# Quantiser signs by chunk, weights in four transfers, and a written-out order of work in a fused attention kernel

**Profile.** How to read it: one execution, slowest core, us unless ns; L and a number is a source line. 1 busy time by engine, 2 the same in 40 slices (tenths; PEclk the granted TensorE clock), 3 DMA queues, 4 the chain that set the end, 5 groups by cost and what they waited for, 6 DMA issues and landing times.

```text
span 361.0 us, 6441 instructions
## 1 busy us (share of the span) xinstructions
PE 336.4 (93%) x2048; PEld 153.7 (43%) x2048; DVE 265.1 (73%) x756; ACT 202.2 (56%) x282; POOL 77.6 (21%) x127
## 2 busy tenths in 40 slices
PE   1999998996999999999999999999999999999973
PEld 0555756553344453444434343333334333434331
DVE  1799989788447988989897998888988968310016
ACT  3563524028456566356466475666657577989710
POOL 3014432022223123212202002203030040321411
PEclk9999996996589999999999999999999999999998
DMA  7703055002203222202200200402104010000003
GB/s 258 251 29 116 3 92 83 6 12 110 45 2 56 44 50 47 49 2 47 45 1 5 44 5 0 87 22 65 42 31 77 2 62 2 5 1 2 0 2 116
DMA packets 11919, 17.32 MB, mean 48 GB/s; under 512 B 2352, under 2 KB 4144, under 8 KB 11888
## 3 DMA queue, kind: packets, MB, share of 16 engines
q1 hardware_dynamic: 10544, 16.26, 19.1%
q10 hardware_dynamic: 1344, 0.66, 0.6%
HBM read 8.26 MB, written 2.36 MB: 29 GB/s over the span
## 4 chain that ended last, share of the span: by engine, by line
PE 79%; DVE 8%; issue 5%; DMA 3%; ACT 2%; SPq 1%; POOL 1%; POOLq 0%; DVEq 0%; ACTq 0%
PE bank L951 19%; PE bank L935 16%; PE bank L916 12%; PE bank L968 9%; PE bank L884 9%; PE bank L995 6%; DMA w_qkv<-L_attn_Wv 2%; PE bank L959 2%; DVE bank L784 2%; PE bank L905 2%; DVE m_neg L779 1%; PE bank L983 1%; DVE shift L718 1%; DMA qst<-q_high 1%; SPq L532 1%
## 5 line engine op out<-in xcount | busy, mean ns | idle before, releaser
L678 ACT ACTIVATE probs<-bank 128x1024 f32<-128x1024 f32 (+2 forms) x160 | 147.1, 940 | 78.9 <-PE bank L935 78.5
L784 DVE CUSTOM_DVE_ANT_0 bank<-bank,causal 128x128 f32<-128x128 f32 (+3 forms) x256 | 118.5, 521 | 31.2 <-PE bank L916 30.7
L779 DVE TENSOR_REDUCE m_neg<-bank 128x2 f32<-128x1024 f32 x64 | 77.2, 1222 | 10.7 <-PE bank L916 10.3
L951 PE MATMUL bank<-probs,v_all 128*32 128x512 f32 (+3 forms) x768 | 81.5, 509 | 0.1
L935 PE MATMUL bank<-qst,kst 50*128 50x512 f32 (+3 forms) x384 | 73.5, 420 | 2.9 <-DVE m_neg L779 1.4
L607 POOL TENSOR_SCALAR_AFFINE_SELECT probs<-probs 128x512 f32<-128x512 f32 x64 | 40.6, 637 | 134.1 <-ACT probs L678 133.7
L935 PEld LDWEIGHTS bank<-qst,kst 50*128 50x128 f32 x384 | 34.4, 190 | 80.5 <-issue 79.7
L916 PE MATMUL bank<-kst,qst 48*128 48x512 f32 (+3 forms) x384 | 65.3, 385 | 2.9 <-ACT kst L669 1.2
L884 PE MATMUL bank<-w_qkv,xnT 128*128 128x256 f32 (+1 forms) x128 | 49.1, 518 | 1.8 <-DMA w_qkv<-L_attn_Wv 1.8
L916 PEld LDWEIGHTS bank<-kst,qst 48*128 48x128 f32 x384 | 35.7, 192 | 29.4 <-issue 25.9
L968 PE MATMUL bank<-w_linT,xnT 128*128 128x512 f32 x64 | 36.5, 661 | 0.0
(11 more groups left out here) (63 smaller groups left out, 217.4 us busy)
## 6 DMA issues: line engine op xcount, KB each, us to landing
x_ring<-L_attn_x SPq DMA_DIRECT2D x16, 256.0 KB, 3.1
qst<-q_high SPq DMA_DIRECT2D x64, 64.0 KB, 2.3
qst<-q_low SPq DMA_DIRECT2D x32, 64.0 KB, 2.3
out<-x_ring SPq DMA_DIRECT2D x8, 256.0 KB, 2.1
w_qkv<-L_attn_Wq SPq DMA_DIRECT2D x1, 1024.0 KB, 7.2
probs<-L_ffn_weight SPq DMA_DIRECT2D x1, 1024.0 KB, 10.5
w_qkv<-L_attn_Wo SPq DMA_DIRECT2D x1, 1024.0 KB, 5.1
qst<-m_home SPq DMA_DIRECT2D x32, 8.0 KB
```

Source lines behind the costliest of these rows:

```text
L678: act.activation(to, pair_view(b, p, w), ACT.Exp, scale=SM_SCALE).then_inc(exp_done, 1)
L779: dve.tensor_reduce(to, pair_view(b, p, w), AX.X, ALU.max, negate=True).then_inc(max_taken, 1)
L784: last = dve.tensor_tensor_reduce(scores, scores, causal[:, W - w:W], -1.0, -LOWEST, ALU.add, ALU.min, accum_out=to[:, i, r:r + 1])
L951: last = pe.matmul(bank[j * 2 * HD:(j + 1) * 2 * HD, ACC_BANK, W - w:W], v_all[:, g, kt, :], probs[:, r % PROBS, j, W - w:W], start=(kt == ...
```

**Old kernel.**

| | before |
|---|---|
| median of 3 runs (lowest to highest) | 366.68 us (363.25 to 367.0) |
| profiled execution, its own time / span | 363.1 / 361.0 us |
| TensorE busy | 336.4 us (93%) |
| VectorE busy | 265.1 us (73%) |
| ScalarE busy | 202.2 us (56%) |
| GpSimd busy | 77.6 us (21%) |
| mean granted TensorE clock | 0.962 |

**Reference program.**

```python
xn = (x - mean(x)) / sqrt(var(x) + 1e-5)
q, k, v = xn @ Wq, xn @ Wk, xn @ Wv            # 32, 8 and 8 heads of 16
q, k = rope(q), rope(k)
s = softmax(causal(q @ k.T / 4)) @ v @ Wo
scale = max(mean(abs(group)), 1e-8)            # groups of 128 columns of weight
w_q = scale * (+1 if group/scale > 0.5, -1 if group/scale < -0.5, else 0)
out = x + s * silu(xn @ w_q.T)
```

**Modification.** The first weights come in four transfers of 128 rows with a semaphore each, and a tile's projections go chunk by chunk (q, then k and v, of one chunk). The signs are two instructions for a chunk in place of eight; the scale is multiplied in by GpSimd afterwards. The maxima are turned by a transpose in place of a product with the identity. The lists of steps, and the PSUM unit that a step takes, are written out as strings of letters in place of the model's result.

```diff
-ARRIVALS = {("x", 0): 3.6, ("x", 1): 7.0, ("x", 2): 9.0, ("x", 3): 11.0, ("w", 0): 8.5, ("weight", 0): 14.0}
...
-ORDERS, HOMES, PLANNED = plan()
+LETTERS = {
+    "PE": {"x": "x_turn", "p": "project", "q": "q_turn", "k": "k_turn", "w": "w_turn", "M": "max",
+           "S": "score", "V": "value", "r": "rows", "b": "back", "l": "linear", "m": "merge", "o": "out"},
...
+ORDER = {
+    "PE": "xpppppppxppxppppxppppxpppxppqpppxppkxppqpppkqppppqkppppppkpppMMpppqkMMMwMkMMMqppppMMrpwpMMpppwpppMMr"
+          "pqpppkwMSMqSMSMSVSSMVrSMlSMSlMSVVSMMllSMMVVrMSbSVVSMSlSMMlMSlMlMMVrSVSbMSVVrSMSVSMbVMMSVVSkMSbSMSVr"
...
+def in_order():
+
+    orders = {}
+    for engine, kinds in sequences().items():
+        ahead = {kind: iter(x) for kind, x in kinds.items()}
+        orders[engine] = [(kind, *next(ahead[kind])) for kind in map(LETTERS[engine].get, ORDER[engine])]
+        assert not any(list(x) for x in ahead.values())
+    takers = [x for x in orders["PE"] if x[0] in UNIT_KINDS and (x[0] != "project" or x[2] == 0)]
+    return orders, dict(zip(takers, map(int, UNIT), strict=True))
+
+ORDERS, HOMES = in_order()
...
+        def by_block(w, c):
+            return w[:, c, :].rearrange("p (n k) -> p n k", k=QUANT)
+        def over_blocks(scale, c):
+            return scale[:, c * NQ:(c + 1) * NQ].unsqueeze(2).broadcast_to([P, NQ, QUANT])
...
-            sp.dma_start(w_qkv[:, :, 0:D], wq.rearrange("(c p) n -> p c n", p=P)).then_inc(wqkv_in, 16)
+            for c in range(DC):
+                sp.dma_start(w_qkv[:, c, 0:D], wq[c * P:(c + 1) * P, :]).then_inc(wqkv_in[c], 16)
...
             def quantise(c):
-                pool.wait_ge(signs_done, NQ * (c + 1))
-                pool.tensor_tensor(w_lin[:, c, :], w_pos, w_neg, ALU.subtract).then_inc(quant_done, 1)
+                pool.wait_ge(signs_done, c + 1)
+                pool.tensor_tensor(w_pos[:, c, :], w_pos[:, c, :], w_neg[:, c, :], ALU.subtract).then_inc(sign_done, 1)
+                pool.wait_ge(sign_done, c + 1)
+                pool.tensor_tensor(by_block(w_lin, c), by_block(w_pos, c), over_blocks(q_scale, c), ALU.mult).then_inc(quant_done, 1)
...
-            for w, lo, hi in ((wk, D, QK), (wv, QK, QKV)):
-                act.dma_start(w_qkv[:, :, lo:hi], w.rearrange("(c p) n -> p c n", p=P)).then_inc(wqkv_in, 16)
+            for c in range(DC):
+                for w, lo, hi in ((wk, D, QK), (wv, QK, QKV)):
+                    act.dma_start(w_qkv[:, c, lo:hi], w[c * P:(c + 1) * P, :]).then_inc(wqkv_in[c], 16)
...
-            def signs(c, i):
+            def signs(c):
                 dve.wait_ge(quant_step, 4)
-                wait(dve, quant_done, c)
-                n, cols = c * NQ + i, slice(i * QUANT, (i + 1) * QUANT)
-                dve.tensor_scalar(w_pos[:, cols], w_lin[:, c, cols], q_above[:, n:n + 1], q_scale[:, n:n + 1],
-                                  ALU.is_gt, ALU.mult)
-                dve.tensor_scalar(w_neg[:, cols], w_lin[:, c, cols], q_below[:, n:n + 1], q_scale[:, n:n + 1],
-                                  ALU.is_lt, ALU.mult).then_inc(signs_done, 1)
+                dve.tensor_tensor(by_block(w_pos, c), by_block(w_lin, c), over_blocks(q_above, c), ALU.is_gt)
+                dve.tensor_tensor(by_block(w_neg, c), by_block(w_lin, c), over_blocks(q_below, c),
+                                  ALU.is_lt).then_inc(signs_done, 1)
...
             def project(t, i):
                 if i == 0:
                     pe.wait_ge(x_copied, t + 1)
-                    pe.wait_ge(wqkv_in, 48)
                     unit_free("project", t, i)
-                c, b = i % DC, unit_banks("project", t, 0)
-                lo, hi, dst = ((0, D, b), (D, QKV, b + 1))[i // DC]
+                c, b = i // 2, unit_banks("project", t, 0)
+                if t == 0 and i % 2 == 0:
+                    pe.wait_ge(wqkv_in[c], 48)
+                lo, hi, dst = ((0, D, b), (D, QKV, b + 1))[i % 2]
...
-                pe.matmul(bank[0:SPAN * HG * 2, MISC_BANK, 0:P], parts, ident_r[:, :], start=True,
-                          stop=True).then_inc(row_turned, 1)
+                pe.transpose(bank[0:SPAN * HG * 2, MISC_BANK, 0:P], parts.bitcast(F32), ident[:, :]).then_inc(row_turned, 1)
```

More of the change, by code:

```diff
@@ L100, in blocks_needed @@
     return max(need) + 1
-ARRIVALS = {("x", 0): 3.6, ("x", 1): 7.0, ("x", 2): 9.0, ("x", 3): 11.0, ("w", 0): 8.5, ("weight", 0): 14.0}
[L108 to L218, removed]
-    add("SP", "w_fetch", (), 0.5, [("PE", "project", NT - 1, 2 * DC - 1)])
-    for k, (t, lo, hi) in enumerate(PARTS):
-        if k < SPAN:
-            add("SP", "x_again", (t,), 0.5, [("ACT", "normalise", NT - 1)])
-        elif k < TAIL:
-            add("SP", "x_again", (t,), 0.5, [("SP", "write", FULL_TILES[t % SPAN])])
-        if k < SPAN or k >= TAIL:
-            add("SP", "write", (t,), 0.5, [("POOL" if k < TAIL else "DVE", "add", k)])
-        misc = "misc" if k < TAIL else None
-        copied = [("ACT", "merge", k - 2)] if k >= TAIL + 2 else []
-        add("PE", "merge", (k,), 0.107 * (hi - lo), [("DVE", "back", blocks_needed(k) - 1)] + copied, misc, [("ACT", "merge", k)])
-        used = [("PE", "out", k - 2, PARTS[k - 2][2] - 1)] if k >= 2 else []
-        add("ACT", "merge", (k,), 0.6, [("PE", "merge", k)] + used)
-        for c in range(lo, hi):
-            add("PE", "out", (k, c), 0.854, [("ACT", "merge", k), ("SP", "w_fetch")], misc if c == lo else None, [("DVE", "finish", k)])
-        adder = "POOL" if k < TAIL else "DVE"
-        old = [("POOL" if k - 2 < TAIL else "DVE", "add", k - 2)] if k >= 2 else []
-        add("DVE", "finish", (k,), 0.7, [("PE", "out", k, hi - 1)] + old)
-        again = [("SP", "x_again", t)] + [("POOL", "add", TAIL - 1)] * (k >= TAIL)
-        add(adder, "add", (k,), 1.3 if k < TAIL else 0.7, [("DVE", "finish", k)] + again)
-    return steps
@@ L242, in plan @@
-def plan():
-    steps = all_steps()
-    ahead = {e: {kind: list(reversed(x)) for kind, x in kinds.items()} for e, kinds in steps.items()}
-    reading = {kind: {x[0]: x[1] for x in steps[e][kind]} for kind, e in FED.items()}
-    orders = {e: [] for e in steps}
-    until = {e: 0.0 for e in steps}
-    known, homes, held = dict(ARRIVALS), {}, []
-    free = {"unit": list(range(UNITS)), "misc": [0]}
-    fed = {kind: [] for kind in FED}
-    tiles, last, now, times = "full", None, 0.0, set(ARRIVALS.values())
-    def come(facts):
-        return all(known.get(f, 1e9) <= now for f in facts)
-    def turn(kind, args, takes):
-        key = TURNS_FOR["PE"][kind] + CHANGE * (TILES.get(kind, "full") != tiles)
-        if kind in FED:
-            fed[kind] = [x for x in fed[kind] if x[1] not in known]
-            left = max(0.0, until[FED[kind]] - now) + sum(x[0] for x in fed[kind])
-            key += SLOPE[kind] * left - HURRY[kind] * (left < SHORT[kind])
-        elif kind in ("linear", "out", "project") and not takes:
-            key -= GO_ON
-        elif kind == "value":
-            more = ahead["PE"]["value"][-2:-1]
-            key -= AFTER_ROUND * (last == "value") + MORE_ROUNDS * any(come(x[2]) for x in more)
-        if kind in FIRST and args[0] < SPAN:
-            key += AT_FIRST + FIRST.index(kind)
-        return key
-    while any(x for kinds in ahead.values() for x in kinds.values()):
-        for h in [h for h in held if come(h[2])]:
-            free[h[0]].append(h[1])
-            held.remove(h)
-        started = False
-        for e in steps:
-            if until[e] > now + 1e-9:
-                continue
-            best = None
-            for kind, rank in TURNS_FOR[e].items():
-                if not ahead[e][kind]:
-                    continue
-                args, cost, needs, takes, frees = ahead[e][kind][-1]
-                if (takes and not free[takes]) or not come(needs):
-                    continue
-                key = turn(kind, args, takes) if e == "PE" else rank
-                if best is None or key < best[0]:
-                    best = (key, kind)
-            if best is None:
-                continue
-            kind = best[1]
-            args, cost, needs, takes, frees = ahead[e][kind].pop()
-            step, begin, hop = (kind, *args), now, HOP + LANDING.get(kind, 0.0) * (e == "SP")
-            if takes:
-                homes[step] = free[takes].pop(0)
-                held.append((takes, homes[step], frees))
-            if e == "PE":
-                ready, split, hop = max([known[f] for f in needs], default=0.0), TILES.get(kind, "full"), PE_HOP
-                if split != tiles:
-                    begin = max(until[e] + DRAIN, now) + LEAD[split]
-                else:
-                    begin = max(until[e], ready + LEAD[split], now + LEAD[split] * (now - until[e] > 1e-6))
-                tiles, last = split, kind
-                if kind in FED:
-                    fed[kind].append((reading[kind][args], (FED[kind], *step)))
-            orders[e].append(step)
-            until[e] = begin + cost
```

(128 more changed lines are left out.)

**Outcome.** Change in run time: -3.3%.

The changed kernel takes 353.65 us (median of 4 runs, 351.65 to 356.39) against 366.71 us: a ratio of 0.967 with a 95% interval of 0.957 to 0.977. The ratios further down leave out four executions that lie far above the others of their kernel (361.63 us of the order alone, 369.67 us with the small products of 128 rows, 449.9 and 452.44 us at a mean granted clock of 0.65 with those of 64 rows), so they can differ a little from the quotient of the medians beside them.

The account below looks back on a forecast made before the run. TensorE, busy 93% of the span, was taken as the bound, so only its idle time and lowered-clock time could go; 3 + 2 + 7 = 12 us off the median of 366.7 gave 355 us, range 346 to 365.

Parts of the forecast that it names:

- clock term: Four 9 us stretches, mostly in the first third: some 7 of 11.3 us of clock not granted to TensorE come back.
- nothing in the order helps TensorE as such: Written-out order of all engines: searched without the lowered clock, nothing in it keeps TensorE busy as such; no size given.
- VectorE's relief: Signs on VectorE, which feeds TensorE too slowly early on: 5.5 us in place of 13.2, 7.7 us less work.
- idle term: TensorE's idle time of 4.3 us in two early stretches, where VectorE feeds too slowly, falls by about 3 us.
- the two stretches that the forecast named: Two 9 us windows where TensorE idles 1.35 and 2.96 us while VectorE is busy 8.60 and 7.61 us.
- weights term: At the start: four chunks let first projections begin while the rest lands; with accumulation interleaved, about 2 us saved.
- The second way for the time to come out: New order stalls on unforeseen waits and the clock falls once more: 8 us lost, about 371 us; slower given 0.08.

Follow-up runs that it names:

- the small products of 128 rows: The changed kernel with 49 small products of 128 rows set between score steps, 98 more changes of array shape; ratio 0.994 (0.992 to 0.997).
- those of 64 rows: The changed kernel with 49 small products of 64 rows set between score steps, no more changes of array shape; ratio 0.976 (0.972 to 0.980).

**Why the time came out as predicted, and why the reasons were partly wrong.**

The forecast was 355 us, range 346 to 365, from three terms: 7 us of clock, 3 us of idle time, 2 us from the weights. Measured: 353.65 us. That the sum came out is in part luck: the idle and weights terms did not come, the clock term came only in part, and a gain that the forecast put at nothing took their place.

The main cause of the gain is the written-out order of the engines' work. The order alone, with the signs, the transfers, the projections and the row turn as before, took 357.62 us against 364.3 (ratio 0.979, 0.973 to 0.985); all the rest of the change in the old order took 368.19 us, 1% more than before. The step of the forecast that failed is that nothing in the order helps TensorE as such, so that the gain would come from VectorE's relief by way of idle time and clock. The order alone gained 6 to 10 us at the same mean clock: 354.23 us for 363.65 to 364.3 at 0.975, 357.35 and 357.9 us for 363.45 and 364.42 at 0.962. TensorE was busy 327.6 us in place of 336.4, with its idle time unchanged (24.9 and 24.6 us).

- **Fewer changes of array shape: a part of that, by estimate.** TensorE's list changes between the full array, halves of its rows and quarters of its columns 292 times in place of 341. With small products of the other shape added, a change cost 0.068 us; with 14 pairs of gate and output products taken apart in the new order (28 changes more), 0.52 us went on four changes in one stretch, 0.13 each, and the kernel took 357.7 us instead of 353.65. So 49 changes are worth an estimated 3 to 6 us, worked out from these two prices. The model that makes the old lists charges for such changes (its constants DRAIN and LEAD), so the forecast could have counted them. TensorEngine Tiling (Array Packing) of the Trainium skill, in Key Properties, says that a change of the tiling mode drains the engine; that a change has a price agrees with the numbers just given, and that it is a drain no row shows. Grouping for its own sake isn't the gain: with 22 products moved together in the old order there were 41 changes fewer, and the kernel took 381.55 us, as TensorE then waited 11.8 us for ScalarE in place of 1.2.
- **The rest of the change on top of the order: about 5 us, with a better clock.** The signs, the projections by chunk and the turned rows, added to the order without the four transfers, gave 350.98 us (ratio 0.965, 0.961 to 0.970) against the 0.979 of the order alone. TensorE waited 3.6 us for VectorE's maxima in place of 6.2, and the mean clock was 0.970 to 0.985 in place of 0.962 to 0.975. This fits the way that the forecast had in mind, VectorE's relief, at about half of the 10 us that it gave to idle time and clock; in the old order it did not show. Which of the three parts brings it no run separates.

**The clock term, 7 us, was right only for the profiled execution.** There the clock not granted from 54 to 108 us fell from 11.9 us to 5.1. It is the fastest of four at 0.970 to 0.985; their mean of 0.977 against the 0.968 of 26 later executions of the kernel before is some 3 us of clock. And a us of clock is not always a us of time. With useless products put into the gaps of the old kernel, the clock stayed at 1.00 from 81 to 108 us where it had lost 8.55 us, and the kernel gained only 3 us. The new order with three transfers took 353.36 us at a mean clock of 0.970 and 350.83 and 351.12 at 0.985, 2.4 us for 5.2 us of clock; the changed kernel itself 356.39 at 0.970 and 351.65 at 0.985, 4.7 us for as much. TensorE: Matmul & The Clock Gate of the Trainium skill, in "What's actually happening", says that the clock is throttled by default and that activity releases it; the filled gaps agree, since adding work raised the clock from 0.50 to 1.00 at 90 to 99 us.

**The idle term, 3 us, was wrong in size.** TensorE idles 24.5 us after and 24.6 before; in the two stretches that the forecast named, 3.8 us in place of 4.3. A later start took 1.3 us of it, so 1.4 us went elsewhere. VectorE was relieved, by 13.2 - 7.4 = 5.8 us (7.7 were forecast: the larger compares took 0.68 us by their median, but two of the eight took 2.03 and 1.29). TensorE still waits 0.9 and 1.3 us for VectorE between 54 and 59 us.

**The weights term, 2 us, had the wrong sign at the start.** Ten transfers that ScalarE issues delay its table load from 3.08 to 6.30 us, and the first projection from 9.69 to 10.95. With three transfers put back the kernel took 350.98 us, not apart from 353.65 by their intervals (0.961 to 0.970 and 0.957 to 0.977).

**Left open.** What in the order makes the rest of its 6 to 10 us, over the changes of shape, is not known: the lists of all engines and the PSUM units changed together. Nor is it shown why the rest of the change makes the old order slower; its first projection there starts at 11.47 us in place of 9.69, and the kernel was not run with that put right. The second way for the time to come out, a further fall of the clock and 371 us, did not occur; the old order with all the rest of the change, 368.19 us, came nearest to it.

**What to carry to other kernels.**

Where TensorE is busy all the time and still too slow, look at what its busy time is made of: at full clock, compare a lone product with two in a row on the timeline, and count the changes of array shape. Group products of one shape only as far as the engines that read the scores still have work in hand; past that a saved 0.1 us turns into waits of up to 1.2 us. Do not take a loss of granted clock for its cost in time: from nothing to nine tenths of it was seen here, by the kernel. And do not read a gain from one profiled execution when the others have another clock. Before splitting a transfer, count what its issues delay on the queue's own engine.

**What the hardware did that was not expected.**

- Useless products made a kernel faster: eight of them in TensorE's gaps, ratio 0.991 (0.989 to 0.994).
- A mean clock of 0.975 or 0.963 made hardly a difference to the old kernel (364.26 and 364.51 us; 364.6 to 365.01 us in the same series), although it is 4 us of clock.
- The clock's second fall can come with no more idle time than where it stays away: with three transfers in the new order the clock stood at 0.52 at 90 to 99 us in the profiled execution (mean 0.970; two others had a mean of 0.985). TensorE had idled 1.40 us of the 9 before it, as in the kernel after (1.41), where it did not fall.
